# Wide cross-attention turned by fp32 transposes: one score product, softmax with queries on partitions

### What is the reference?

```python
q = (x @ Wq).reshape(b, n, heads, -1)      # b 4, n 512, heads 16, 64 each
k = (ctx @ Wk).reshape(b, j, heads, -1)    # j 77
v = (ctx @ Wv).reshape(b, j, heads, -1)
scale = q.shape[-1] ** (-0.5)
sim = jnp.einsum('bihd,bjhd->bhij', q, k) * scale
attn = jax.nn.softmax(sim, axis=-1)
out = jnp.einsum('bhij,bjhd->bihd', attn, v).reshape(b, n, -1)
return out @ Wo + bo
```

### What does the change do?

In wide cross-attention the second score product, the shift and the product for the sums are gone. On the scores with queries on the partitions VectorE adds the negated maxima (`less`), ScalarE takes the exponential (`exp`), VectorE sums over the keys (`total`) and inverts (`inverse`), GpSimd scales (`scale`). TensorE turns each 128x77 block by an fp32 transpose (`turn`, 8 for each unit, 16 for each group), ScalarE copies them to SBUF (`keep`), `values` follows as before, and ScalarE copies the heads out (`keep_heads`). In layer 0 the low half of q goes from VectorE to GpSimd (`lo_q`). Keys, leads and lengths of the scheduler are set anew.

```diff
+        self.turned = self.wide and self.cross
...
-LENGTH = {"L0s": 31.0, "L0c": 11.5, "L1s": 12.5, "L1c": 6.5, "L2s": 28.0, "L2c": 11.0, "L3s": 12.5, "L3c": 6.5}
+LENGTH = {"L0s": 31.0, "L0c": 11.0, "L1s": 12.5, "L1c": 6.5, "L2s": 28.0, "L2c": 10.0, "L3s": 12.5, "L3c": 6.5}
...
-        lo = pl.add("lo", "dve", key + 0.04, 70 + n * 1.15, [hi, add], G=G, a=a, s=s)
+        if a.turned and cross_k is None:
+            lo = pl.add("lo_q", "pool", key + 0.04, 60 + n * 2.3, [hi, add], G=G, a=a, s=s)
+        else:
+            lo = pl.add("lo", "dve", key + 0.04, 70 + n * 1.15, [hi, add], G=G, a=a, s=s)
...
-    lead = max(10.0, L) if a.wide and not a.cross else 13.0 if a.wide else LEAD_NARROW_CROSS if a.cross else LEAD_NARROW
+    lead = max(10.0, L) if a.wide and not a.cross else 9.0 if a.wide else LEAD_NARROW_CROSS if a.cross else LEAD_NARROW
...
-        tp = max(tm - max(L, 9.0), pl.project_key)
+        tp = max(tm - (15.0 if a.turned else max(L, 9.0)), pl.project_key)
...
+        if a.turned:
+            turned_unit(pl, G, old2, p, key, t0 + 0.5 * L * p)
+    if a.turned:
+        turned_values(pl, G, units, t0 + L)
+        return
...
+def turned_unit(pl, G, old2, p, key, tt):
+    a, red = G.a, G.maxima[-1]
+    red.frees = []
+    less = pl.add("less", "dve", key + 0.02, 740, [red], G=G, p=p)
+    less.frees, less.fill, less.red = [red.fill], red.fill, red
+    ex = pl.add("exp", "act", key + 0.03, 580, [less], G=G, p=p, t=0)
+    total = pl.add("total", "dve", key + 0.04, 707, [ex, old2 and old2.turned.get((p, "scale"))], G=G, p=p)
+    inverse = pl.add("inverse", "dve", key + 0.05, 110, [total], G=G, p=p)
+    scale = pl.add("scale", "pool", key + 0.06, 1450, [inverse], G=G, p=p)
+    turn = pl.add("turn", "pe", tt, 8 * 109, [scale], banks=2, G=G, p=p)
+    keep = pl.add("keep", "act", tt + 0.01, 905, [turn], G=G, p=p)
+    keep.frees = [turn]
+    total.old = old2.turned.get((p, "scale")) if old2 else None
+    for st in (ex, total, inverse, scale, turn, keep):
+        st.less, st.ex, st.total, st.inverse, st.scale, st.turn = less, ex, total, inverse, scale, turn
+    G.turned[p, "less"], G.turned[p, "scale"] = less, scale
+    G.probs[p, 0] = keep
+    G.scored.append(red.fill)
+def turned_values(pl, G, units, t1):
+    a = G.a
+    G.parts = G.maxima[-1]
+    old = heads_before(pl, G, 2)
+    V = pl.add("values", "pe", t1 + 1.0, 1780, [G.probs[0, 0], G.probs[1, 0], G.v, old], mode="col", banks=2, G=G, t=0)
+    V.old = old
+    G.V.append(V)
+    G.valued = G.holder = V
+    m = pl.turn("heads_out", OUT_SLOTS)
+    G.m = m
+    G.heads = G.norm = pl.add("keep_heads", "act", t1 + 2.0, 905, [V, pl.out_free[m]], G=G)
+    G.heads.frees, G.heads.hold = [V], pl.out_free[m]
+    project_out(pl, G, t1 + 2.0)
+    for u in units:
+        pl.unit_free[u] = [G.scored[-1]]
...
-SOONER = {"values": -2.0}
+SOONER = {"values": -2.0, "less": 20.0}
...
+        totals = sb("totals", [P, 2, 2, 2, QT])
...
+                    elif kind == "turn":
+                        if fresh("pe", st.scale):
+                            pe.wait_ge(*done(st.scale))
+                        for j in range(2):
+                            for q in range(QT):
+                                last = nc.tensor.transpose(banks[0:NC, st.bank + j, q * P:(q + 1) * P],
+                                                           probs[:, st.less.slot, j, q * NC:(q + 1) * NC], ident32[:])
...
+                    elif kind == "exp" and a.turned:
+                        if fresh("act", st.less):
+                            act.wait_ge(*done(st.less))
+                        lifted = probs[:, st.less.slot, :, 0:QT * NC]
+                        last = nc.scalar.activation(lifted, lifted, ACT.Exp, scale=a.scale)
+                    elif kind == "keep":
+                        if fresh("act", st.turn):
+                            act.wait_ge(*done(st.turn))
+                        last = nc.scalar.activation(probs[0:NC, st.slot, :, :], banks[0:NC, st.turn.bank:st.turn.bank + 2, :],
+                                                    ACT.Identity)
+                    elif kind == "keep_heads":
+                        if fresh("act", G.valued):
+                            act.wait_ge(*done(G.valued))
+                        if fresh("act", st.hold):
+                            act.wait_ge(*done(st.hold))
+                        last = nc.scalar.activation(heads_out[:, G.m, :, :], unit(G.holder), ACT.Identity)
...
+                    elif kind == "less":
+                        for x in st.slot_after:
+                            if fresh("dve", x):
+                                dve.wait_ge(*done(x))
+                        if fresh("dve", st.red):
+                            dve.wait_ge(*done(st.red))
+                        maxima = neg_max[:, G.par, :, :, 0].rearrange("p t (j u) -> p t j u", u=2)[:, :, :, st.p]
+                        src = unit(st.fill)[:, :, 0:QT * NC].rearrange("p j (q k) -> p j q k", k=NC)
+                        to = probs[:, st.slot, :, 0:QT * NC].rearrange("p j (q k) -> p j q k", k=NC)
+                        last = nc.vector.tensor_tensor(to, src, maxima.rearrange("p t j -> p j t").unsqueeze(3)
+                                                       .broadcast_to([P, 2, QT, NC]), ALU.add)
+                    elif kind == "total":
+                        if fresh("dve", st.ex):
+                            dve.wait_ge(*done(st.ex))
+                        if fresh("dve", st.old):
+                            dve.wait_ge(*done(st.old))
+                        src = probs[:, st.less.slot, :, 0:QT * NC].rearrange("p j (q k) -> p j q k", k=NC)
+                        last = nc.vector.tensor_reduce(totals[:, G.par, st.p, :, :], src, AXIS_X, ALU.add)
+                    elif kind == "inverse":
+                        if fresh("dve", st.total):
+                            dve.wait_ge(*done(st.total))
+                        whole = totals[:, G.par, st.p, :, :]
+                        last = nc.vector.reciprocal(whole, whole)
...
+                    elif kind == "lo_q":
+                        if fresh("pool", st.hi):
+                            pool.wait_ge(*done(st.hi))
+                        low = 0 if st.part == "q" else 2
+                        last = nc.gpsimd.tensor_tensor(qk[:, st.unit + st.p, low + 1, :], rope_buf[:, st.r, 0, :],
+                                                       qk[:, st.unit + st.p, low, :], ALU.subtract)
+                    elif kind == "scale":
+                        if fresh("pool", st.inverse):
+                            pool.wait_ge(*done(st.inverse))
+                        lifted = probs[:, st.less.slot, :, 0:QT * NC].rearrange("p j (q k) -> p j q k", k=NC)
+                        last = nc.gpsimd.tensor_tensor(lifted, lifted, totals[:, G.par, st.p, :, :].unsqueeze(3)
+                                                       .broadcast_to([P, 2, QT, NC]), ALU.mult)
```

More of the change, by code:

```diff
@@ L107, in __init__ @@
         self.par = n % 2
-        self.maxima, self.scored, self.probs = [], [], {}
+        self.maxima, self.scored, self.probs, self.V, self.turned = [], [], {}, [], {}
+        self.parts = self.rows = None
 class Step:
@@ L564, in one_group @@
     narrow_second = not a.wide and g % 2 == 1
-    G.V = []
     if a.wide:
@@ L634, in finish, with project_out @@
     pl.recip_free = G.heads
+    project_out(pl, G, tend)
+def project_out(pl, G, tend):
+    a, s, g = G.a, G.s, G.g
     if g % 2 == 0:
@@ L792, in schedule @@
             best = None
-            current = lanes["pe"]["scores"][-1].key if lanes["pe"]["scores"] else 1e9
+            current = min([lanes["pe"][k][-1].key for k in ("scores", "turn") if lanes["pe"][k]] + [1e9])
             for kind, queue in lanes[eng].items():
@@ L821, in schedule @@
                         continue
-                if kind == "exp":
+                if kind == "less" or kind == "exp" and not st.a.turned:
+                    slot = None
                     for k, state in enumerate(slots):
[L824 to L828, removed]
+                        if is_free(state, eng):
+                            t = visible(state[1], eng)
+                            if slot is None or t < slot[0]:
+                                slot = (t, k)
+                    if slot is None:
                         continue
+                    spot = slot
                 best = (cost, kind, st, spot)
@@ L880, in schedule @@
                 G = st.G
-                if G.a.wide and st.t == 0:
+                if G.a.turned:
+                    G.probs[st.p, 0].slot = st.slot
+                    slots[st.slot] = ("free", [G.V[0]])
+                elif G.a.wide and st.t == 0:
                     slots[st.slot] = ("free", [G.norm])
```

### What does the profiler show before the change?

The page is one execution under the profiler, slowest core; times in us unless marked ns, Lnnn a source line. Parts: engine busy times, 40 slices in busy tenths (PEclk is TensorE's granted clock), DMA queues, the critical chain, the costliest instruction groups (busy, mean ns, idle before and its releaser), DMA issues.

```text
span 2195.3 us, 34205 instructions
## 1 busy us (share of the span) xinstructions
PE 2057.6 (94%) x14330; PEld 747.3 (34%) x14330; DVE 1386.0 (63%) x1878; ACT 1218.4 (56%) x1535; POOL 645.9 (29%) x368
## 2 busy tenths in 40 slices
PE   6999999999999988888899999999999998888897
PEld 3333333333444322223333333333344442222232
DVE  5877787776776678875464445444344447887642
ACT  2444444444566577667664444444455555776775
POOL 2566666667222000000013545444520000000000
PEclk8999999999999899889999999999999999998998
DMA  7000000000100100000000000000000000000000
GB/s 194 1 1 1 1 1 1 1 1 1 40 1 1 47 10 1 1 1 1 1 15 1 1 1 1 1 1 1 1 1 1 1 1 0 1 1 1 1 5 15
DMA packets 29866, 19.76 MB, mean 9 GB/s; under 512 B 21072, under 2 KB 26896, under 8 KB 29200
## 3 DMA queue, kind: packets, MB, share of 16 engines
q1 hardware_dynamic: 29280, 15.47, 2.8%
q10 hardware_dynamic: 432, 2.10, 0.2%
HBM read 16.51 MB, written 1.05 MB: 8 GB/s over the span
## 4 chain that ended last, share of the span: by engine, by line
PE 55%; DVE 8%; ACT 6%; issue 2%; POOLq 0%; POOL 0%; DVEq 0%; ACTq 0%
PE banks L1352 8%; PE banks L1375 7%; PE banks L1332 6%; PE banks L1383 6%; DVE neg_max L1761 5%; PE banks L1267 5%; PE banks L1428 4%; PE banks L1410 4%; ACT probs L1575 3%; PE banks L1435 2%; PE banks L1250 2%; PE banks L1255 2%; PE banks L1392 2%; PE banks L1358 2%; PE banks L1312 1%
## 5 line engine op out<-in xcount | busy, mean ns | idle before, releaser
L1761 DVE TENSOR_REDUCE neg_max<-banks 128x2 f32<-128x1024 f32 (+1 forms) x640 | 711.4, 1134 | 328.4 <-PE banks L1332 327.4
L1575 ACT ACTIVATE probs<-banks 128x1024 f32<-128x1024 f32 (+1 forms) x640 | 643.6, 1022 | 419.0 <-PE banks L1358 305.9
L1873 POOL TENSOR_TENSOR probs<-probs 128x1024 f32<-128x1024 f32 x192 | 462.0, 2431 | 336.6 <-PE banks L1375 284.1
L1352 PE MATMUL banks<-qk 64*128 64x512 bf16 (+1 forms) x2048 | 313.4, 386 | 41.5 <-DVE neg_max L1761 19.6
L1332 PE MATMUL banks<-qk 64*128 64x512 bf16 (+1 forms) x2048 | 303.1, 387 | 22.5 <-DVE neg_max L1761 9.5
L1375 PE MATMUL banks<-probs,vs 128*32 128x512 f32 x2048 | 246.0, 598 | 0.5 <-ACT probs L1575 0.3
L1877 POOL TENSOR_TENSOR heads_out<-heads_out,recip 128x512 f32<-128x512 f32 x32 | 40.6, 1268 | 699.2 <-ACT recip L1593 699.2
L1863 POOL TENSOR_TENSOR rope_buf<-rope_buf 128x512 f32<-128x512 f32 (+1 forms) x104 | 128.4, 1253 | 245.0 <-DVE rope_buf L1712 245.0
L1352 PEld LDWEIGHTS banks<-qk 64*128 64x128 bf16 (+1 forms) x2048 | 87.0, 94 | 332.9 <-issue 105.3
L1332 PEld LDWEIGHTS banks<-qk 64*128 64x128 bf16 (+1 forms) x2048 | 91.7, 94 | 211.6 <-issue 53.6
L1383 PE MATMUL banks<-probs,vs 128*32 128x512 f32 x1024 | 149.5, 659 | 1.3 <-ACT probs L1575 0.9
(11 more groups left out here) (164 smaller groups left out, 2378.5 us busy)
## 6 DMA issues: line engine op xcount, KB each, us to landing
wide_cross<-cross_in SPq DMA_DIRECT2D x2, 1536.0 KB, 7.3
region<-kept_in SPq DMA_DIRECT2D x2, 768.0 KB, 4.3
wide_self<-self_in SPq DMA_DIRECT2D x1, 1536.0 KB, 6.6
wide_self<-self_in ACTq DMA_DIRECT2D x1, 1024.0 KB, 5.0
xs<-x_in SPq DMA_DIRECT2D x4, 256.0 KB, 6.6
wide_self<-self_in SPq DMA_DIRECT2D x16, 64.0 KB, 5.9
wide_cross<-cross_in SPq DMA_DIRECT2D x16, 64.0 KB, 6.9
out<-xs SPq DMA_DIRECT2D x4, 256.0 KB, 2.4
```

The costliest lines, as they stand in the source:

```text
L1352: last = nc.tensor.matmul(banks[0:nk, st.bank + j, :], k_side(G, st.p, kl)[rows, lo:lo + nk], q_side(G, st.p, ql)[rows, :], start=n == 0, ...
L1575: last = nc.scalar.activation(probs[0:a.nk, st.slot, :, :], banks[0:a.nk, st.fill.bank:st.fill.bank + 2, :], ACT.Exp, scale=a.scale)
L1761: last = nc.vector.tensor_reduce(to, src, AXIS_X, ALU.max, negate=True)
L1873: last = nc.gpsimd.tensor_tensor(so_far, so_far, probs[:, G.probs[st.p, st.t].slot, :, :], ALU.add)
```

### How long did it take before?

| what | value |
|---|---|
| median of 3 | 2195.2 us (2194.27 to 2200.41) |
| profiled execution: time, span | 2197.05 us, 2195.3 us |
| PE busy | 2057.6 us (94%) |
| DVE busy | 1386.0 us (63%) |
| ACT busy | 1218.4 us (56%) |
| POOL busy | 645.9 us (29%) |
| granted TensorE clock, mean | 0.967 of full speed |

### What was predicted before the run?

The prediction took TensorE to bound wide cross-attention: 3.09 us removed less 2.33 us added gives 0.76 us a group, 24 us over 32 groups, off 2195 us. It forecast 2171 us, range 2145 to 2220.

### What happened to the run time?

Run time went up by 0.59%.

The changed kernel takes 2206.28 us (median of 10 runs, 2198.76 to 2208.81) beside 2194.14 us for the kernel before (median of 10). The ratio is 1.0059, with a 95% interval of 1.0038 to 1.0080: a little slower, where 2171 us was forecast.

The account below looks back on a forecast made before the run.

Parts of the forecast that it names:

- TensorE sets the time in wide cross-attention: In two stretches of wide cross-attention TensorE is busy 98.6 and 99.5 of 100 us; the other engines have slack.
- Four products go, 3.09 us a group: Wide cross-attention: maxima turn 0.25 us, two score products 0.77 each, two shift products 0.22 each, normalising product 0.86 leave.
- sixteen transposes come, 2.33 us: Wide cross-attention: 16 fp32 128x77 transposes a group, one record each at 0.146 us, cost 2.33 us.
- gain 0.76 us a group, 24 us in all: Wide cross-attention: each group gains 0.76 us if a transpose leaves one record; 24 us over 32 groups.
- The strongest way to slower: Each transpose leaves two records: 4.67 us, group loses 1.58 us, about 2246 us; chance of slower by over 0.3% 0.22.
- VectorE gets at most 22 us more in 100: Wide cross-attention: subtraction and sum, 3.2 us a group, add at most 22 us to VectorE's 72.6 in 100.
- The longer chain of a group: Wide cross-attention: subtract, exp, sum, reciprocal, scale, transpose, copy cost a few us at the seams of stages; groups overlap.
- the narrower weights: Transposes in wide cross-attention: 77 stationary columns instead of 128 may add somewhat to the gain, roughly balancing the seams.
- every other layer keeps its time: Layers outside wide cross-attention: no change of time was forecast for them; the whole 24 us comes off 2195 us.

### Why was the prediction wrong?

The main cause of the slower time: in this program an instruction stream that the change does not touch was ordered anew. The program's scheduler issues no narrow score product while another waits for its exponential. It counts them, up at a score product and down at an exponential, and the change took the score products out of wide cross-attention but left its exponentials in the count. So the limit no longer held in the narrow layers 1 and 3 (heads of 8), and these took 50.1 us longer (378.8 to 408.6 us and 335.9 to 356.2 us). That ate up the 39.6 us by which the wide layers were shorter in the profiled executions. With those exponentials left out of the count and nothing else changed, the changed kernel takes 2166.7 us beside 2196.4 us (ratio 0.9891, 0.9823 to 0.9959); with the count spoiled alone (the score products of wide cross-attention not counted up), the old kernel takes 2240.0 us (1.0218, 1.0170 to 1.0266).

Point by point:

- *TensorE sets the time in wide cross-attention, so products removed there come off the end of that stage.* Right. TensorE stays the busiest engine, 95.0 and 98.1 of 100 us in two stretches. In layer 0 it held less well: from 627 to 633 us the chain of waits of the kernel before ran over VectorE. With the count put right the changed kernel is 29.6 us faster than the one before (9 to 39 by the interval).
- *Four products go, 3.09 us a group; sixteen transposes come, 2.33 us; gain 0.76 us a group, 24 us in all.* The mechanism was right; the nearness of 24 us to the 29.6 us measured with the count put right is partly luck, since two errors offset each other. The first is the price. A transpose takes 0.109 us on the chain of waits (1.75 us for 16), not 0.146 us. The 0.146 us are a mean of busy time over three runs of eight records of an fp32 product with the identity, which spreads the start of each run over few records; inside such a run of the kernel before, one record starts 0.112 us after the other. By chain prices the sum is 3.09 - 1.75 = 1.34 us a group, 42.9 us over 32 groups, and TensorE's busy time did fall by 39.8 us with the count put right (2057.6 to 2017.8 us). The second is new idle time: the span fell by only 26.9 us, so TensorE idles 12.9 us more. The wide layers themselves gained 31.7 us there (17.5 and 14.2 us by the ends of the layers), in one execution of each.
- *The strongest way to slower: each transpose leaves two records, 2246 us.* It did not happen: 16 transposes left 16 records. The kernel became slower for another reason.
- *VectorE gets at most 22 us more in 100 and stays under TensorE.* Right: 74.6 of 100 us in layer 0 and 59.6 in layer 2, after 72.6 and 44.0. Subtraction and sum take 0.79 and 0.78 us a pass, as estimated.
- *The longer chain of a group costs a few us at the seams of stages.* Right in kind. The forecast set it against the narrower weights, so at about nothing; but TensorE has 95.0 busy us of 100 after 98.6 in layer 0 with the change, and the 12.9 us of new idle time above show that it was not nothing.
- *The gain of 24 us comes off 2195 us, so every other layer keeps its time.* Here the prediction failed. It put the narrow layers 1 and 3 at no change and gave no reason; no instruction of theirs is in the diff, yet that is where the 50.1 us went, because their order was made anew. Layer 3 has the same VectorE work in 356 us as in 336 us (217.5 and 217.8 us busy), with its maximum products and reductions waiting for each other all along: 21.7 us of idle time before reductions in one stretch of 100 us, after 11.6.

In layer 3, where the clock hardly moved (0.91 after 0.92), most of the loss is TensorE's idle time, 16.7 of 20 us. In layer 1, where it fell from 0.95 to 0.88, most is TensorE's busy time, 23.2 us more beside 7.8 us more idle time; how much of that the lower clock alone makes was not separated. Both clocks were back at 0.95 and 0.92 when the count was right, with nothing else changed, and with the count spoiled alone the old kernel had 0.90 in both, so the slower clock followed from the order. Over whole executions the mean clock on record is 0.954 to 0.960 in all 14 runs with the limit lost, and 0.962 to 0.977 in all 11 with the limit kept. The corrected kernel still has 5.4 us more in layer 1 than the kernel before; why was not looked into.

The Trainium skill, Perfetto Trace Analysis, section Optimization Strategy, says that the same gap repeating on the engine that should be saturated can mean that there isn't enough SBUF or PSUM for the next tile. The trace agrees in part: the maximum products wait for the reductions, which by the program give back their PSUM banks (5.1 us in 100, after none of note). But the banks were as many as before; it was the order in which products took them that had changed.

### What carries over to other kernels?

Where a program fixes its own order, a diff has to be read for the scheduler's state too: every counter that one kind of step raises and another lowers needs both, and a kind that is removed or renamed on one side leaves it adrift for all that follows. After such a change compare the lengths of the stages that were *not* touched; if one of them grows while its engines do the same work, look at the order before looking at the hardware. A lower granted clock can itself follow from the order, as in layer 1. The scheduler's own estimate of the whole, which needs no chip, already held part of the loss: it falls from 2145.6 us for the kernel before to 2137.9 us with the change, and to 2120.5 us with the count put right. And price a long run of records by the step from one record to the next in its nearest row, not by a mean of busy time over short runs: 0.112 us here, where the mean gave 0.146.

### What did the runs show of the hardware?

The fp32 transpose through TensorE was cheaper than the fp32 product with the identity, by the number of records and not by the price of one. A transpose of 128x77 leaves one matmul record and takes 0.109 us in a run of 16; a product of 128x128 with the identity leaves two records, and 8 records (4 products) take 0.89 us on the chain, 0.22 us a product. The transposes are thus quicker by 2.0. By busy time from 600 to 700 us it is the same: 15.2 us for 120 transposes and 2.1 us for 8 products, 0.127 and 0.26 us each. The Trainium skill, TensorE: Matmul & The Clock Gate, section Terms, says that transpose mode is four times faster for FP32; these rows bear out the direction, and 2.0 against the identity product here. Two stretches with transposes, from 600 to 700 and from 1600 to 1700 us of the changed kernel, kept the full granted clock, 2.4 GHz (1.00 in both); with the count put right the first had 0.98, and that from 1700 to 1800 us 0.95.
